# Cross-attention kernel: the projection's PSUM banks, the order in slot 4, and the place of the value remainders on GpSimd

## The diff under test

It has three parts. The projections (y) take turns with kv, q and v in the two job banks and are left out of the ring's order. In slot 4 the probabilities-times-values products stand right behind the scores, the two halves of context job 2 are placed around the first transpose, and ScalarE's order follows (the high parts of sequences 0 and 1 are made in slot 4 rather than in the next slot 0, that of sequence 2 at the head of slot 2's copies). GpSimd makes the remainders of sequences 0, 1 and 2 ahead of the slot's scale.

```diff
+BANKS = [("kv", 3), ("kv", 4), ("y", 0), ("q", 0), ("v", 0), ("y", 1), ("v", 1), ("q", 1), ("kv", 0), ("y", 2), ("q", 2),
+         ("kv", 1), ("y", 3), ("v", 2), ("v", 3), ("kv", 2)]
-RING = [("tr", 0, 0), ("tr", 0, 1), ("tr", 0, 2), ("y", 0, 0), ("tr", 0, 3),
-        ("pv", 1, 2), ("pv", 1, 3), ("tr", 1, 0), ("tr", 1, 1), ("y", 1, 1), ("tr", 1, 2), ("tr", 1, 3),
-        ("tr", 2, 0), ("tr", 2, 1), ("tr", 2, 2), ("y", 2, 2), ("tr", 2, 3),
-        ("tr", 3, 0), ("tr", 3, 1), ("y", 3, 3), ("tr", 3, 2), ("tr", 3, 3),
+RING = [("tr", 0, 0), ("tr", 0, 1), ("tr", 0, 2), ("tr", 0, 3),
+        ("pv", 1, 2), ("pv", 1, 3), ("tr", 1, 0), ("tr", 1, 1), ("tr", 1, 2), ("tr", 1, 3),
+        ("tr", 2, 0), ("tr", 2, 1), ("tr", 2, 2), ("tr", 2, 3),
+        ("tr", 3, 0), ("tr", 3, 1), ("tr", 3, 2), ("tr", 3, 3),
         ("pv", 4, 0), ("pv", 4, 1), ("tr", 4, 0), ("tr", 4, 1), ("tr", 4, 2), ("tr", 4, 3)]
...
 # GpSimd, slot(g, n)
+                if n in (0, 2) and live(g - 1, G):
+                    oT_low(g - 1, n)
+                if n == 0 and live(g - 1, G):
+                    oT_low(g - 1, 1)
                 if live(g, G):
                     scale(g, n)
                 if n == 0:
-                    if live(g - 1, G):
-                        oT_low(g - 1, 0)
-                        oT_low(g - 1, 1)
...
                 if n == 2 and live(g - 1, G):
-                    oT_low(g - 1, 2)
                     oT_low(g - 1, 3)
...
 # ScalarE, slot(g, n): oT_high(g - 1, 0) and (g - 1, 1) leave n == 0
                 if n == 2:
+                    if live(g - 1, G):
+                        oT_high(g - 1, 2)
                     if live(g + 1, G):
                         evacuate(g + 1, ("q", 1))
...
                 if n == 4:
-                    if live(g + 1, G):
-                        evacuate(g + 1, ("kv", 2))
                     if live(g, G):
                         copy_oT(g, n, 0)
                         copy_oT(g, n, 1)
+                    copy_pT(g, n, 0)
+                    if live(g, G):
+                        oT_high(g, 0)
+                        oT_high(g, 1)
+                    if live(g + 1, G):
+                        evacuate(g + 1, ("kv", 2))
+                    copy_pT(g, n, 1)
                     if live(g + 1, G):
                         evacuate_values(g + 1)
-                    copy_pT(g, n, 0)
-                    copy_pT(g, n, 1)
                     copy_pT(g, n, 2)
...
 # VectorE, add_residual(g, s)
-                ring = ring_ps[RING.index(("y", s, s)) % 2]
+                ps = job_ps[bank_of(g, ("y", s))]
...
 # TensorE, project(g, s); wait_bank now walks back two places in BANKS
-                at = RING.index(("y", s, s))
-                wait_ring(g, at)
+                wait_bank(g, ("y", s))
+                ps = job_ps[bank_of(g, ("y", s))]
...
 # TensorE, slot(g, n)
                 if n == 4:
-                    if live(g + 1, G):
-                        context_last(g + 1, 2)
-                        context_first(g + 1, 2)
                     values(g, n, 0)
                     values(g, n, 1)
+                    if live(g + 1, G):
+                        context_last(g + 1, 2)
                     transpose_p(g, n, 0)
+                    if live(g + 1, G):
+                        context_first(g + 1, 2)
                     transpose_p(g, n, 1)
```

More of the change, by code:

```diff
@@ L71, in bank_of @@
 def bank_of(g, job):
-    if isinstance(g, int) and (g == 0 and job in FIRST or g == G - 1 and job in LAST):
-        return (FIRST if job in FIRST else LAST).index(job) % 2
-    return SEQ.index(job) % 2
+    if isinstance(g, int) and g == 0 and job in FIRST:
+        return FIRST.index(job) % 2
+    return BANKS.index(job) % 2
 def unit_of(g, n):
@@ L555, in oT_high @@
                 act.wait_ge(oT_copied, b + 1)
-                if s >= 2:
-                    after(act, y_filled, b - 1)
+                after(act, y_filled, b - 1)
                 act.activation(oT[0][:, s % 2, :, :], oT_raw[:, s % 2, :, :], ACT.Copy).then_inc(oT_hi_made, 1)
@@ L593, in slot @@
                 if n == 0:
-                    if live(g - 1, G):
-                        oT_high(g - 1, 0)
                     if live(g, G):
@@ L598, in slot @@
                     copy_pT(g, n, 0)
-                    if live(g - 1, G):
-                        oT_high(g - 1, 1)
                     copy_pT(g, n, 1)
@@ L629, in slot @@
                     if live(g - 1, G):
-                        oT_high(g - 1, 2)
                         oT_high(g - 1, 3)
@@ L729, in add_residual @@
                 after(dve, y_stored[s % 2], (g * (NB // 2) + s // 2) * 16)
-                dve.tensor_tensor(y[:, s % 2, :], ring[:, 0:C], x_res[:, s % 2, :], ALU.add).then_inc(y_made, 1)
+                dve.tensor_tensor(y[:, s % 2, :], ps[:, 0:C], x_res[:, s % 2, :], ALU.add).then_inc(y_made, 1)
             dve.memset(w_q2[CT:P, 2, :], 0.0).then_inc(w_q2_padded, 1)
@@ L794, in small_jobs, with wait_bank @@
                     last.then_inc(small_filled, 1)
-            def wait_bank(g, job):
-                after(pe, job_emptied, job_count(g, job) - 2)
+            def wait_bank(body, job):
+                if isinstance(body, int) and body == -1:
+                    after(pe, job_emptied, FIRST.index(job) - 1)
+                    return
+                at = BANKS.index(job)
+                while True:
+                    at -= 2
+                    if at < 0:
+                        at, body = at + len(BANKS), body - 1
+                    kind, i = BANKS[at]
+                    if isinstance(body, int) and body == -1:
+                        pe.wait_ge(job_emptied, len(FIRST) - 1 + at % 2)
+                        return
+                    if kind == "y":
+                        if live(body - 1, G):
+                            pe.wait_ge(y_made, (body - 1) * NB + i + 1)
+                            return
+                    else:
+                        group = body + 1 if BANKS[at] in FIRST else body
+                        if live(group, G):
+                            pe.wait_ge(job_emptied, job_count(group, BANKS[at]))
+                            return
             def context_last(g, i):
                 job = ("kv", i)
-                wait_bank(g, job)
+                wait_bank(g - 1 if job in FIRST else g, job)
                 dst = job_ps[bank_of(g, job)][:, :].rearrange("p (b t) -> p b t", b=NB)
@@ L842, in query @@
                 job = ("q", i)
-                wait_bank(g, job)
+                wait_bank(g - 1, job)
                 ps = job_ps[bank_of(g, job)]
@@ L918, in wait_ring @@
                         return
-                    if kind == "y" and live(gg, G):
-                        pe.wait_ge(y_made, gg * NB + i + 1)
-                        return
             def transpose_p(g, n, q):
@@ L964, in project @@
                     for a, c in ((0, 0), (0, 1), (1, 0)):
-                        last = pe.matmul(ring_ps[at % 2][:, 0:C], oT[a][:, s % 2, k, :], w_o[c][:, k, :],
+                        last = pe.matmul(ps[:, 0:C], oT[a][:, s % 2, k, :], w_o[c][:, k, :],
                                          start=(k == 0 and (a, c) == (0, 0)), stop=(k == 2 and (a, c) == (1, 0)))
@@ L1048, in slot @@
                 if n == 4:
+                    values(g, n, 0)
+                    values(g, n, 1)
                     if live(g + 1, G):
                         context_last(g + 1, 2)
+                    transpose_p(g, n, 0)
+                    if live(g + 1, G):
                         context_first(g + 1, 2)
-                    values(g, n, 0)
-                    values(g, n, 1)
-                    transpose_p(g, n, 0)
                     transpose_p(g, n, 1)
```

## What the kernel has to compute

```python
q = _heads(hidden_states @ to_q_w)
h_txt = _sdpa(q, _heads(ehs_txt @ to_k_w), _heads(ehs_txt @ to_v_w))        # tokens 0..76
h_obj = _sdpa(q, _heads(ehs_obj @ to_k_object_w), _heads(ehs_obj @ to_v_object_w))   # 77..80
h_oth = _sdpa(q, _heads(ehs_oth @ to_k_others_w), _heads(ehs_oth @ to_v_others_w))   # 81..84
h_ip = _sdpa(q, _heads(ehs_ip @ to_k_ip_w), _heads(ehs_ip @ to_v_ip_w))     # 85..127
out = _merge(h_txt) + SCALE_OBJ * _merge(h_obj) + SCALE_OTH * _merge(h_oth) + SCALE_IP * _merge(h_ip)
out = out @ to_out_w + to_out_b
out = (out + residual) / RESCALE
```

## Where the time went without the edit

| | |
|---|---|
| median of 3 runs | 1648.59 us (1647.4 to 1648.71) |
| profiled execution | 1648.32 us, span 1646.5 us |
| PE busy | 1539.2 us (93%) |
| DVE busy | 1283.4 us (78%) |
| ACT busy | 1145.7 us (70%) |
| POOL busy | 981.0 us (60%) |
| granted TensorE clock | 0.992 of full |
| chain that ended last | issue 47%, POOL 40%, PE 7% |

### Its profile

How to read it: one execution, slowest core, us unless ns; L and a number is a source line. 1 busy time by engine, 2 the same in 40 slices (tenths; PEclk the granted TensorE clock), 3 DMA queues, 4 the chain that set the end, 5 groups by cost and what they waited for, 6 DMA issues and landing times.

```text
span 1646.5 us, 44931 instructions
## 1 busy us (share of the span) xinstructions
PE 1539.2 (93%) x16248; PEld 1336.5 (81%) x16248; DVE 1283.4 (78%) x1744; ACT 1145.7 (70%) x1926; POOL 981.0 (60%) x779
## 2 busy tenths in 40 slices
PE   7989999999999999999999999999999999999997
PEld 3578888888888888888888888888888888888886
DVE  2578788887888878888788887888878888788883
ACT  2276777677777777677777677777677767777764
POOL 2356765655766565666565666565666565576644
PEclk9999999999999999999999999999999999999997
DMA  7335544445544445444444454544454443554433
GB/s 266 103 143 182 192 166 174 172 148 189 193 165 160 185 151 187 180 172 165 175 164 172 180 185 156 188 165 155 180 192 166 174 172 148 190 193 162 167 140 138
DMA packets 106592, 282.30 MB, mean 171 GB/s; under 512 B 11393, under 2 KB 56898, under 8 KB 102466
## 3 DMA queue, kind: packets, MB, share of 16 engines
q1 hardware_dynamic: 106562, 281.88, 46.7%
HBM read 90.56 MB, written 23.51 MB: 69 GB/s over the span
## 4 chain that ended last, share of the span: by engine, by line
issue 47%; POOL 40%; PE 7%; DVE 2%; DMA 1%; ACT 1%; POOLq 0%; SPq 0%; DVEq 0%; ACTq 0%
POOL probs L401 25%; POOL oT L411 6%; POOL probs L404 3%; POOL c L382 3%; POOL x_lo L390 3%; PE ring_ps L792 2%; PE ring_ps L965 1%; PE s_ps L897 1%; PE ring_ps L932 1%; DVE l_seg L707 1%; PE job_ps L813 1%; DMA vT<-in_cT_small 1%; DMA small_scratch<-pT 1%; DVE m_seg L675 1%; PE job_ps L835 1%
## 5 line engine op out<-in xcount | busy, mean ns | idle before, releaser
L401 POOL TENSOR_TENSOR probs<-probs,rl 128x1232 f32<-128x1232 f32 x320 | 578.6, 1831 | 201.6 <-DVE rl L718 201.6
L675 DVE TENSOR_REDUCE m_seg<-s_ps 128x16 f32<-128x1232 f32 x320 | 355.8, 1155 | 242.3 <-PE s_ps L897 242.3
L533 ACT ACTIVATE pT<-ring_ps 128x512 f32<-128x512 f32 x640 | 375.5, 597 | 204.1 <-PE ring_ps L932 199.0
L932 PE MATMUL ring_ps<-ident_r,probs_r 128*128 128x128 f32 x2560 | 323.4, 254 | 49.1 <-DVE y_all L730 18.7
L932 PEld LDWEIGHTS ring_ps<-ident_r,probs_r 128*128 128x128 f32 x2560 | 278.7, 145 | 94.1 <-DVE y_all L730 33.7
L689 DVE TENSOR_TENSOR probs<-s_ps,m_seg 128x1232 f32<-128x1232 f32 x320 | 354.2, 1150 | 0.0
L707 DVE TENSOR_REDUCE l_seg<-probs 128x16 f32<-128x1232 f32 x320 | 353.2, 1148 | 1.1 <-ACT probs L517 1.1
L517 ACT ACTIVATE probs<-probs 128x2048 f32<-128x2048 f32 x160 | 305.4, 1909 | 0.7 <-DVE probs L693 0.7
L835 PE MATMUL job_ps<-c,w 128*128 128x312 f32 x1860 | 305.4, 313 | 0.0
L390 POOL TENSOR_TENSOR x_lo<-x_raw,x_hi 128x512 fp32r<-128x512 f32 x93 | 118.4, 1289 | 282.2 <-ACT x_hi L511 282.2
L835 PEld LDWEIGHTS job_ps<-c,w 128*128 128x128 f32 x1860 | 269.5, 188 | 10.3 <-issue 10.3
(11 more groups left out here) (67 smaller groups left out, 1536.2 us busy)
## 6 DMA issues: line engine op xcount, KB each, us to landing
probs_r<-probs SPq DMA_DIRECT2D x320, 512.0 KB, 2.9
c_in<-in_cT SPq DMA_DIRECT2D x32, 1024.0 KB, 6.0
x_raw<-in_xT SPq DMA_DIRECT2D x32, 768.0 KB, 4.5
x_res<-in_x SPq DMA_DIRECT2D x128, 160.0 KB, 2.7
out<-y_all SPq DMA_DIRECT2D x128, 160.0 KB, 3.0
small<-small_scratch SPq DMA_DIRECT2D x31, 80.0 KB, 5.8
small_scratch<-pT SPq DMA_DIRECT2D x1, 2400.0 KB, 10.4
c_few<-in_cT_small SPq DMA_DIRECT2D x1, 768.0 KB, 6.3
```

The lines of the kernel that those rows point to most:

```text
L401: pool.tensor_tensor(pr[:, :, a:e], pr[:, :, a:e], r[:, :, s:s + 1].broadcast_to((P, UH, e - a)), ALU.mult)
L533: act.activation(pT[:, h:h + QH, :], ring[:, :].rearrange("p (h s) -> p h s", h=QH), ACT.Copy)\
L675: dve.tensor_reduce(m_seg[:, :, k:k + 1], s_heads[:, :, a:e], axis=AX.X, op=ALU.max).then_inc(max_reduced, 1)
L932: last = pe.transpose(ring_ps[at % 2][:, k * S:(k + 1) * S].bitcast(fp32r), probs_r[:, q * QH + k, :], ident_r[:, :])
```

## A guess before measuring

TensorE was taken to hold the pace, so its waits are time. 1.7 us times 31 groups, 53 us, and some 3 us from the last group: 1648.6 - 56 = 1592 us, 8 in 10 between 1576 and 1617 us.

## Measured

Change in run time: -4.3%.

| | before | changed |
|---|---|---|
| median | 1647.99 us (1647.26 to 1648.71, 4 runs) | 1577.53 us (1576.54 to 1579.38, 4 runs) |
| span of the profiled execution | 1646.5 us | 1576.0 us |
| PE busy | 1539.2 us (93%) | 1507.0 us (96%) |
| DVE busy | 1283.4 us | 1282.5 us |
| granted TensorE clock | 0.992 | 0.994 |

The ratio is 0.9574, with a 95% interval of 0.9557 to 0.959: faster by 70.5 us. VectorE does the same work in the same time; the clock hardly moved, and in the steady state it was at full speed in both traces. What changed is how long TensorE waits.

The account below looks back on a forecast made before the run.

Parts of the forecast that it names:

- 1.7 us a group in slots 0 to 3: TensorE's waits in slots 0 to 3, 1.8 us a group, would go, less a piece that comes back.
- The one wait that was said to come back: Slot 3: the turn of values 3 needs the bank of sequence 3's projection, so waits for its residual add, ending at 889.73.
- Slot 4 gains nothing, within 0.3 us either way: Slot 4: the 0.6 us wait for oT goes, but context 2, filled about 2.5 us later, delays the next scores.
- The scales that come later on GpSimd cost nothing: GpSimd: scales come up to 2 us later, but their moves land about 1 us before the transposes need them.
- The end: The last group, where the same waits are longer, would give some 3 us.
- its 31st group: The gain of 1.7 us a group was counted for 31 groups, 53 us.
- The rival, ScalarE's chain in slot 4: Slot 4's ScalarE chain and later scales cost over 2 us a group beyond the gain, near 1662 us; chance of slower 0.04.

## Review

### Why the prediction was right, and which of its terms were off

The forecast was 1592 us, between 1576 and 1617, faster with a chance of 0.90. Measured were 1577.5 us, near the lower end. The direction and the mechanism held; two terms of a group's sum were mis-sized, in opposite directions, and one of them outside its own bound. Inside the larger term the allowance for a wait that comes back was too small as well.

**The main cause.** TensorE sets the pace. A group of four sequences is worked in five slots, each from one block of scores to the next, and in slots 0 to 3 TensorE waited for the GpSimd remainder, for a copy of transposed probabilities and for the residual add. With only the projections moved out of the two PSUM banks of the transposes and into those of the other products the kernel took 1607.4 us, and with only the remainders (and their high parts) made earlier 1620.0 us, against 1647.0 us before. With both, and the old order in slot 4, it took 1564.5 us: these two parts carry 82.4 us. The third part, values right behind the scores in slot 4, costs: undoing it brought the changed kernel from 1577.5 to 1564.5 us, and alone it made the kernel before 17.8 us slower. The ratios of the 1577.5 and the 1564.5 us to the kernel before, 0.9574 and 0.9491, have intervals that do not meet.

**"1.7 us a group in slots 0 to 3": right cause, too small.** They gave 2.59 us. The forecast took the idle time in TensorE's wait rows as the price of the waits, 1.8 us, less 0.1 us for one that comes back. Measured from start to start, with the same pair of instructions in both kernels, each wait was dearer:

| TensorE's wait before | idle by the row | start to start, before and changed | what its removal gave |
|---|---|---|---|
| slot 0, projection, remainder | 0.36 us | 0.88, 0.35 | 0.53 us |
| slot 1, projection, copy of pT | 0.39 us | 0.92, 0.44 | 0.48 us |
| slot 1, last transposes, add | 0.19 us | 0.71, 0.28 | 0.43 us |
| slot 2, projection, remainder | 0.59 us | 1.10, 0.35 | 0.75 us |
| slot 3, last transposes, add | 0.34 us | 0.86, 0.27 | 0.59 us |

Timelines of TensorE for the last two lines of the table (L932 and L952 are transposes, L965 and L985 projections, L882 and L905 turns of values, that is, the transposition of a sequence's values), the kernel before and then the changed one:

```profile
877.63 0.52 PE L932 MATMUL ring_ps<-ident_r,probs_r 128*128 128x128 f32 x4
878.73 1.56 PE L965 MATMUL ring_ps<-w_o,oT 128*128 128x320 f32 x9 [0.59 <-POOL oT L411]
...
886.90 1.55 PE L965 MATMUL ring_ps<-w_o,oT 128*128 128x320 f32 x9
888.55 0.53 PE L932 MATMUL ring_ps<-ident_r,probs_r 128*128 128x128 f32 x4
888.92 0.52 PE L882 MATMUL job_ps<-ident,vT 128*128 128x128 f32 x3
889.78 0.54 PE L932 MATMUL ring_ps<-ident_r,probs_r 128*128 128x128 f32 x4 [0.34 <-DVE y_all L730]
890.16 0.51 PE L882 MATMUL job_ps<-ident,vT 128*128 128x128 f32 x3
```
```profile
886.59 0.51 PE L952 MATMUL ring_ps<-ident_r,probs_r 128*128 128x128 f32 x4
886.94 1.55 PE L985 MATMUL job_ps<-w_o,oT 128*128 128x320 f32 x9
...
895.10 1.55 PE L985 MATMUL job_ps<-w_o,oT 128*128 128x320 f32 x9
896.49 0.46 PE L952 MATMUL ring_ps<-ident_r,probs_r 128*128 128x128 f32 x4
896.79 0.52 PE L905 MATMUL job_ps<-ident,vT 128*128 128x128 f32 x3
897.06 0.54 PE L952 MATMUL ring_ps<-ident_r,probs_r 128*128 128x128 f32 x4
897.97 0.55 PE L905 MATMUL job_ps<-ident,vT 128*128 128x128 f32 x3 [0.38 <-DVE y_all L733]
```

The idle times sum to 1.87 us, what their removal gave to 2.78 us. Idle time is counted from the end of a block as the profile models it. When nothing is in the way, the next instruction starts before that end: the three matmuls of a turn of values last 0.52 us in the row, but the transposes behind them start 0.27 or 0.28 us after their start. A wait loses this overlap too. In the Trainium skill, Perfetto Trace Analysis, section "Tensor Engine Instruction (MATMUL, LD_WEIGHTS)", TensorE's end time in a profile is an estimate from the instruction's size, and other engines see its semaphore only after PSUM has acknowledged the write. The first of these agrees with the rows here, where the modelled end of a turn of values lies about 0.25 us behind the next start; no run here measures the second.

A sixth wait stood in no row of waits. In slot 3 of the kernel before, the transposes right behind the projection start 1.65 us after it, 0.05 us behind the end of a copy of transposed probabilities, whose bank they need; in the changed kernel they start 1.39 us after it. That is 0.26 us more a group, and the row shows it as a gap of 0.10 us without a releaser. The copy, on ScalarE:

```profile
887.90 0.60 ACT L533 ACTIVATE pT<-ring_ps 128x512 f32<-128x512 f32 x1
```

**The one wait that was said to come back came.** The turn of values 3 waits for the residual add of sequence 3, since it now needs that bank. Its row shows 0.38 us idle; start to start it lost 0.53 us (0.91 against 0.38), where the forecast had allowed 0.1 us. The transposes ahead of it got ahead, and slot 3 still gave 0.35 us. With the six waits that went, 3.04 us, this makes 2.5 of the 2.59 us.

**"Slot 4 gains nothing, within 0.3 us either way": failed.** It lost 0.42 us. The chain was named rightly: the fill of context 2, its evacuation of 1.91 us, the copy of the second transpose block, the copy of vT, then the scores. It ran as forecast, with its start 0.17 us later than put (858.70 us against scores at 851.63, where the forecast had 6.9 us), and it kept the scores until 862.01, 0.13 us behind the end of the last copy (the scores do not read vT, but the counter that they wait for is raised only with its copy). The forecast added durations back to back and left out the gaps between a copy's end, the release and the start of what was released, 0.21 us in all, 0.13 of them ahead of the scores. With the later fill that is 0.38 us, nearly the whole error.

**The scales that come later on GpSimd cost nothing**, as forecast. The scales of slots 0 and 2 start 2.0 us later behind their scores than before, and between 800 and 1050 us the changed kernel shows one wait of TensorE for the moved probabilities, of 0.2 us. **The end gave 0.9 us, not 3**; 3.7 us came at the start instead, which the forecast had at nothing; there the new banks of the projections alone bring the first full group's slot 0 from 116.45 to 111.81 us. The two make 4.6 us, and the forecast's 3 us and its 31st group 4.7 us: that they agree is luck.

So the gain of slots 0 to 3 was 0.9 us a group larger than forecast and slot 4 was 0.4 us worse: a net 0.5 us times 30 groups is the 15 us between 1592 and 1577. The errors in part cancelled: with slot 4 at the length that was forecast the time falls below the stated range, as the 1564.5 us with the old order in slot 4, 9.95 us long, show.

**The rival, ScalarE's chain in slot 4, was real** but was 0.4 us a group, where it needed over 2 us beyond the gain to make the kernel slower.

### What to carry to other kernels

Two banks that take turns tie every user to the one two places before it, whatever either does: a long user whose release hangs on another engine (here a projection with its residual add) belongs where its neighbours have slack, and its waits must be looked for again at the new place. On a pipelined engine, price a wait by start-to-start differences against an undisturbed pair, not by the idle time in its row. When a change has several parts, put a sum to each: here one part of three cost 13 us of a gain of 82, and two others were worth more together than one by one, since the same stretch (here slot 2) waited for both. A counter that is raised by the last of several copies holds up whoever needs only the first.

### What the runs showed that was not expected

TensorE's busy time is no constant of the work. With the same 16248 matmuls and no change of clock in the steady state it fell from 1539.2 to 1507.0 us, and in one group from 46.42 to 45.55 us. Views by stretch, one group each, of the kernel before and the changed one (stretch, its length, then busy time and instructions of PE, PEld, DVE, ACT, POOL, the granted clock, DMA share, GB/s):

```profile
848.89:897.88 48.99, 46.42 (x506) 41.06 (x507) 39.73 (x56) 35.65 (x61) 30.40 (x24) 1.00 0.47 173
```
```profile
851.63:898.45 46.82, 45.55 (x508) 41.05 (x507) 39.72 (x54) 35.68 (x60) 30.43 (x25) 1.00 0.48 181
```

VectorE's, ScalarE's and GpSimd's times and those of the weight loads stayed within 0.03 us. Blocks of matmuls overlap in the rows when they follow each other closely, and a block behind or ahead of a wait shows its full length, so part of every wait is booked as busy. The Trainium skill says in Perfetto Trace Analysis, section "Identifying the Most-Contended Engine", that matmul busy share is a poor measure of how near TensorE is to its limit, and names in its place the share of peak arithmetic and the weight loads' share. Here the loads' time stayed nearly the same (1336.5 and 1332.9 us) and their share rose from 81% to 85% with the shorter span, while the matmuls' busy time fell by 2% with the same work, which agrees.
